# Attention and feed-forward block: parts of Q and K in two buffers, the second group's work and the loads at other places of the schedule

**Profiler page.** How to read it: one execution, slowest core, us unless ns; L and a number is a source line. 1 busy time by engine, 2 the same in 40 slices (tenths; PEclk the granted TensorE clock), 3 DMA queues, 4 the chain that set the end, 5 groups by cost and what they waited for, 6 DMA issues and landing times.

```text
span 280.6 us, 6337 instructions
## 1 busy us (share of the span) xinstructions
PE 244.8 (87%) x2424; PEld 225.3 (80%) x2424; DVE 193.9 (69%) x353; ACT 151.3 (54%) x297; POOL 142.6 (51%) x215
## 2 busy tenths in 40 slices
PE   6586958759687979999999999999989999999990
PEld 6485847658586979999989898899879889999980
DVE  2793455687657857585989698969887876654505
ACT  3642445662546465767485747565654655445430
POOL 7459564659175917573937474656637523112000
PEclk9979786987759979999999999999999999999996
DMA  6999441251322134113401440135010010010111
GB/s 196 322 225 354 124 134 61 76 135 37 95 67 69 41 96 107 29 40 96 134 1 55 118 127 9 49 87 136 2 39 4 0 41 1 2 37 2 37 37 37
DMA packets 23949, 22.88 MB, mean 82 GB/s; under 512 B 2928, under 2 KB 23664, under 8 KB 23920
## 3 DMA queue, kind: packets, MB, share of 16 engines
q1 hardware_dynamic: 23104, 22.29, 27.8%
q10 hardware_dynamic: 816, 0.20, 0.3%
HBM read 7.60 MB, written 2.10 MB: 35 GB/s over the span
## 4 chain that ended last, share of the span: by engine, by line
PE 54%; DVE 22%; issue 6%; POOL 5%; DMA 4%; SPq 4%; ACT 3%; ACTq 1%; DVEq 0%; POOLq 0%
PE p_y L812 14%; PE p_mm L742 5%; DVE row_max L650 5%; PE p_s L887 4%; PE p_g L742 4%; PE p_mm L744 4%; PE p_mm L743 4%; PE p_g L743 4%; PE p_g L744 4%; SPq L298 4%; PE p_st L776 3%; DVE spikes L610 3%; DMA Q<-parts 3%; DVE prob L701 2%; DVE qk_rest L675 2%
## 5 line engine op out<-in xcount | busy, mean ns | idle before, releaser
L650 DVE TENSOR_REDUCE row_max<-p_s 128x4 f32<-128x512 f32 x64 | 43.7, 683 | 34.7 <-PE p_s L887 34.6
L812 PE MATMUL p_y<-w_proj_raw,h_act 128*128 128x256 f32 x256 | 61.6, 384 | 0.0
L462 ACT ACTIVATE prob<-p_st 128x512 f32<-128x512 f32 x64 | 38.1, 596 | 28.4 <-PE p_st L776 23.6
L812 PEld LDWEIGHTS p_y<-w_proj_raw,h_act 128*128 128x128 f32 x256 | 46.2, 190 | 5.0
L742 PE MATMUL p_g<-x_hi,w_fc_hi 128*128 128x256 f32 x128 | 39.7, 310 | 0.0
L373 POOL TENSOR_SCALAR m_rest<-row_max 128x16 f32<-128x16 f32 x16 | 4.1, 254 | 69.1 <-DVE row_max L650 69.1
L383 POOL TENSOR_TENSOR prob<-prob 128x512 f16<-128x512 f32 x32 | 36.1, 1127 | 5.9 <-ACT prob L462 5.9
L743 PE MATMUL p_g<-x_lo,w_fc_hi 128*128 128x256 f32 x128 | 36.4, 284 | 0.0
L744 PE MATMUL p_g<-x_hi,w_fc_lo 128*128 128x256 f32 x128 | 36.3, 284 | 0.0
L887 PE MATMUL p_s<-K,Q 96*128 96x128 bf16 x256 | 28.0, 238 | 5.3 <-DMA Q<-parts 3.4
L509 ACT ACTIVATE h_act<-p_g 128x512 f32<-128x512 f32 x32 | 19.1, 595 | 21.5 <-PE p_g L744 20.9
(11 more groups left out here) (103 smaller groups left out, 606.6 us busy)
## 6 DMA issues: line engine op xcount, KB each, us to landing
K<-parts SPq DMA_DIRECT2D x48, 128.0 KB, 2.4
Q<-parts SPq DMA_DIRECT2D x48, 128.0 KB, 2.4
ctx_raw<-ctx_t SPq DMA_DIRECT2D x8, 256.0 KB, 2.7
out<-X SPq DMA_DIRECT2D x8, 256.0 KB, 2.1
X<-x SPq DMA_DIRECT2D x1, 1024.0 KB, 8.9
w_fc_raw<-wfc_t SPq DMA_DIRECT2D x1, 1024.0 KB, 6.6
w_proj_raw<-wproj_t SPq DMA_DIRECT2D x1, 1024.0 KB, 9.9
X<-x SPq DMA_DIRECT2D x1, 768.0 KB, 6.6
```

Source lines behind the costliest of these rows:

```text
L462: nc.scalar.activation(prob[:, i % PB, :], p_st[:, :], ACT.Exp, scale=SCALE).then_inc(exp_done, 1)
L650: nc.vector.tensor_reduce(row_max[:, n % 3, HQ * q:HQ * (q + 1)], p_s[:, :, :], AX.X, ALU.max).then_inc(max_done, 1)
L812: last = nc.tensor.matmul(p_y[:, k, :], h_act[:, buf, j, toks], W_raw["proj"][:, 2 * i + j, :], start=2 * i + j == 0 and k == 0, stop=2 * ...
```

**Timings so far.**

| quantity | value |
|---|---|
| time, median of three | 279.98 us |
| profiled execution | 282.42 us, span 280.6 us |
| granted TensorE clock, mean of the span | 0.93 |
| busy over the span: TensorE, VectorE, ScalarE, GpSimd | 244.8, 193.9, 151.3, 142.6 us |
| TensorE busy in the ten stretches of 10 us from 0 to 100 us | 7.06, 6.84, 7.36, 7.41, 8.27, 6.22, 8.98, 6.77, 8.43, 7.75 us |
| TensorE busy from 200 to 240 and from 240 us to the end | 38.18 and 33.33 us |
| the chain that ended last, by engine | TensorE 54%, VectorE 22%, issue 6%, GpSimd 5%, DMA 4%, SyncE's queue 4%, ScalarE 3% |

**Computes.**

```python
def layernorm(x):                       # eps 1e-5, over the last axis, no scale or shift
    return (x - mean(x)) / sqrt(var(x) + 1e-5)

def attention(q, k, v):                 # 16 heads of 16, S = 128
    Q, K, V = (heads(a @ w.T + b) for a, w, b in ((q, w_q, b_q), (k, w_k, b_k), (v, w_v, b_v)))
    attn = softmax(einsum('bhsd,bhtd->bhst', Q, K) / sqrt(16))
    return merge(einsum('bhst,bhtd->bhsd', attn, V)) @ w_o.T + b_o

def ffn(x):
    h = square(relu(x @ W_fc.T))
    y = h @ W_proj.T
    mem, spikes = 0, 0
    for _ in range(5):
        mem = 0.9 * mem + y - (mem > 1)
        spikes += (mem > 1)
    return spikes / 5

# x: 16 x 128 x 256, ctx: 16 x 128 x 256, W_fc: 1024 x 256, W_proj: 256 x 1024, all float32
x = x + attention(layernorm(x), ctx, ctx)
x = x + ffn(layernorm(x))
```

**Patch.**

- `parts` has two buffers, chosen by the group's parity, and the semaphores of the restackings are split in the same way.
- Some steps are issued at other quarters: `lead_at` takes a lead off a group's place. K and Q of the second group come three quarters sooner, its context two, V of the first group two. The two later steps of V's split on GpSimd and ScalarE come one quarter later. The first normalisations, the split of w_v and that of w_fc come sooner.
- x is loaded in four pieces; the two of the second half and w_proj are issued after the first restackings, and w_v before the second piece of x.
- For the first 24 quarters the scores alternate between two banks, `p_s` and `p_g`, which the feed-forward stage uses only from u = 18. Q of the first three groups goes to `p_y`, which is free at that time too.
- SyncE issues the DMA of the maxima, which ScalarE did. On GpSimd a quarter's `prob_lo` now comes before the split of the maxima.

```diff
     T_S1, T_MAX, T_MSPLIT, T_MT = -8, -7, -4, -3
     T_ST, T_PLO, T_PV, T_OEV, T_OT, T_OP = 0, 1, 2, 6, 7, 8
-    T_NORM1, T_CTX, T_XT = -20, -17, -18
+    T_NORM1, T_CTX, T_XT = -22, -17, -20
     T_QK = [-13, -14]
     T_V, T_XB = -10, -1
+
+    LEAD_CTX, LEAD_V, LEAD_QK = [0, 2], [2], [[0, 3], [0, 3]]
     T_DEV2, T_NORM2, T_XT2 = 13, 14, 16
     T_G = [18, 20, 22, 24]
     T_H = [21, 23, 25, 27]
     T_Y, T_LIF, T_FIN = 27, [29, 30, 31, 32, 33], 34
-    T_STATS1, T_DEV1, T_ONES, T_WO = [-17, -11, -10, -9], [-15, -8], [-10, -6], -2
-    STATS1 = [(GB, 2 * GB), (2 * GB, B // 2), (B // 2, B - GB), (B - GB, B)]
-    T_FC = 4
+    T_STATS1, T_DEV1, T_ONES, T_WV, T_WO = [-19, -11, 2, 5], [-17, -8, 6], [-10, -6], -16, -2
+    STATS1 = [(GB, 2 * GB), (2 * GB, B // 2), (B // 2, B - 2 * GB), (B - 2 * GB, B)]
+    DEV1 = [(GB, 2 * GB), (2 * GB, B // 2), (B // 2, B)]
+    T_X = [-2, 2]
+    T_PROJ = 6
+    T_FC = -4
     PLO_DVE = (0, 2)
     def plo_on_dve(i):
         return i % NQ in PLO_DVE
+
+    FILL = T_G[0] - T_S1 - 2
+    FILL_GROUPS = 3
     QUARTERS = range(min(T_NORM1, T_CTX), (G - 1) * GQ + T_FIN + 1)
...
     def group_at(u, start):
         return at(u, start, GQ, G)
+
+    def lead_at(u, start, lead):
+
+        for g in range(G):
+            if u == start + GQ * g - (lead[g] if g < len(lead) else 0):
+                return g
+        return None
...
-        parts = sb("parts", [P, KINDS, PARTS, C, GT], BF16)
+        parts = sb("parts", [P, 2, KINDS, PARTS, C, GT], BF16)
...
-            if g == 0 and kind == 0:
-                return p_g[:, m, :]
+            if kind == 0 and g < FILL_GROUPS:
+                return p_y[:, m, :]
             return p_mm[:, GT * m:GT * (m + 1)]
-
-        x_in = [sem("x_in_first"), sem("x_in_half"), sem("x_in_rest")]
+        def scores(i):
+
+            if i < FILL and i % 2:
+                return p_g[:, :, :].rearrange("p j (h s) -> p (j h) s", s=S)
+            return p_s[:, :, :]
+
+        def scores_read(i):
+
+            return i if i > FILL else i - 1
+
+
+        x_in = [sem("x_in_first"), sem("x_in_half"), sem("x_in_third"), sem("x_in_rest")]
...
             sp.dma_start(bias_qk[:, :], qk_bias).then_inc(bias_qk_in, 16)
+            load_w("v", wv_t)
             load_x(GB, B // 2, x_in[1])
-            load_w("v", wv_t)
             sp.dma_start(bias_v[:, :], b_v.partition_broadcast(P)).then_inc(bias_v_in, 16)
             sp.dma_start(bias_o[:, :], b_o.partition_broadcast(P)).then_inc(bias_o_in, 16)
-            load_x(B // 2, B, x_in[2])
             for u in QUARTERS:
+                n = batch_at(u, T_MT)
+                if n is not None:
+
+                    sp.wait_ge(mcopy_done, n + 1)
+                    g, k = divmod(n, GB)
+                    sp.dma_start(Q[ROWS:ROWS_M, g % QKB, :, S * k:S * (k + 1)], m_rows[:, n % 2, :])\
+                      .then_inc(mrow_in, 16)
                 for kind in range(KINDS):
-                    g = group_at(u, T_QK[kind] + 2)
+                    g = lead_at(u, T_QK[kind] + 2, LEAD_QK[kind])
                     if g is not None:
                         if g == QKB - 1:
...
                                     sp.dma_start(dst.rearrange("d (h m) t -> d h (m t)", m=C),
-                                                 parts[:, kind, part, :, :].rearrange("p m t -> p (m t)"))\
-                                        .then_inc(stacked[kind], 16)
-                g = group_at(u, T_CTX + 2)
+                                                 parts[:, g % 2, kind, part, :, :].rearrange("p m t -> p (m t)"))\
+                                        .then_inc(stacked[kind][g % 2], 16)
+                g = lead_at(u, T_CTX + 2, LEAD_CTX)
                 if g is not None and g + 1 < G:
                     load_ctx(g + 1)
                 if u == T_QK[0] + 2:
                     load_w("o", wo_t)
                     load_w("fc", wfc_t)
+                for i in range(2):
+                    if u == T_X[i]:
+                        load_x(B // 2 + 2 * GB * i, B // 2 + 2 * GB * (i + 1), x_in[2 + i])
+                if u == T_PROJ:
                     load_w("proj", wproj_t)
                 g = group_at(u, T_FIN)
...
             for u in QUARTERS:
+                i = quarter_at(u, T_PLO)
+                if i is not None and not plo_on_dve(i):
+
+                    pool.wait_ge(exp_done, i + 1)
+                    nc.gpsimd.tensor_tensor(prob_lo[:, i % PB, :], prob[:, i % PB, :], prob_hi[:, i % PB, :],
+                                            ALU.subtract).then_inc(plo_pool_done, 1)
...
-                g = group_at(u, T_V + 2)
+                g = lead_at(u, T_V + 3, LEAD_V)
                 if g is not None:
...
-                g = group_at(u, T_V + 4)
+                g = lead_at(u, T_V + 5, LEAD_V)
                 if g is not None:
...
-                    ones_of_k(1, (qk_c[0], 1))
+                    ones_of_k(1, (ctx_lo_done, 2))
...
-                    ones_of_k(2, (v_c, 1))
-                if u == T_DEV1[0]:
-                    pool.wait_ge(aggr1_done, 2 * GB)
-                    deviation(0, GB, 2 * GB, dev1_done)
-                if u == T_DEV1[1]:
...
-                    pool.wait_ge(aggr1_done, B)
-                    deviation(0, 2 * GB, B, dev1_done)
+                    ones_of_k(2, (qk_c[0], 2))
+                for i in range(len(DEV1)):
+                    if u == T_DEV1[i]:
+                        pool.wait_ge(aggr1_done, DEV1[i][1])
+                        deviation(0, DEV1[i][0], DEV1[i][1], dev1_done)
...
-                g = group_at(u, T_V + 3)
+                g = lead_at(u, T_V + 4, LEAD_V)
...
-                g = group_at(u, T_CTX)
+                g = lead_at(u, T_CTX, LEAD_CTX)
                 if g:
...
-                        if g:
-                            act.wait_ge(stacked[kind], 16 * BLOCKS * g)
+                        if g >= 2:
+                            act.wait_ge(stacked[kind][g % 2], 16 * BLOCKS * (g // 2))
                         for m in range(C):
-                            nc.scalar.activation(parts[:, kind, 0, m, :], p_qk(kind, g, m), ACT.Identity,
+                            nc.scalar.activation(parts[:, g % 2, kind, 0, m, :], p_qk(kind, g, m), ACT.Identity,
                                                  bias=bias_qk[:, C * kind + m:C * kind + m + 1]).then_inc(qk_a[kind], 1)
...
                     copy(m_rows[:, n % 2, :], p_t_bf[0:PARTS * H, 0:S]).then_inc(mcopy_done, 1)
-                    act.wait_ge(mcopy_done, n + 1)
-                    g, k = divmod(n, GB)
-                    act.dma_start(Q[ROWS:ROWS_M, g % QKB, :, S * k:S * (k + 1)], m_rows[:, n % 2, :])\
-                       .then_inc(mrow_in, 16)
...
                 g = group_at(u, T_NORM1)
                 if g is not None:
-                    act.wait_ge(dev1_done, min(g, 2) + 1)
+                    act.wait_ge(dev1_done, (1, 2, 3, 3, 4)[min(g, 4)])
                     if g:
                         act.wait_ge(xt_done, g)
...
                     dve.wait_ge(s_done, i + 1)
-                    nc.vector.tensor_reduce(row_max[:, n % 3, HQ * q:HQ * (q + 1)], p_s[:, :, :],
+                    nc.vector.tensor_reduce(row_max[:, n % 3, HQ * q:HQ * (q + 1)], scores(i),
                                             AX.X, ALU.max).then_inc(max_done, 1)
...
-                        dve.wait_ge(x_in[1 if i < 2 else 2], 16)
+                        dve.wait_ge(x_in[max(i, 1)], 16)
                         statistics(*STATS1[i])
-                        if i == 0:
-                            aggregate(GB, 2 * GB)
-                        if i == len(STATS1) - 1:
-                            aggregate(2 * GB, B)
+                        if i != 2:
+                            aggregate(*DEV1[min(i, 2)])
...
                             pe.wait_ge(w_lo_done["fc"], W_SLICES)
+                            pe.wait_ge(max_done, FILL)
                         if i == 0:
                             pe.wait_ge(xt2_lo, g + 1)
...
                             pe.wait_ge(w_in["proj"], 16)
+                            pe.wait_ge(qk_r[0], C * FILL_GROUPS)
                         if i == 0 and g:
                             pe.wait_ge(y_done, g)
...
                 for kind in range(KINDS):
-                    g = group_at(u, T_QK[kind])
+                    g = lead_at(u, T_QK[kind], LEAD_QK[kind])
                     if g is not None:
                         name = ("q", "k")[kind]
                         if g == 0:
                             pe.wait_ge(w_lo_done[name], 1)
                         pe.wait_ge((xt_lo_done, ctx_lo_done)[kind], g + 1)
                         src = ((xt_hi, xt_lo), (ctx_hi, ctx_lo))[kind]
-                        if g or kind:
+                        if kind == 1 or g >= FILL_GROUPS:
                             free(mm_reader)
+                        elif g:
+                            pe.wait_ge(qk_r[kind], C * g)
```

(49 more changed lines are left out.)

**Effect.** Slower: a run takes 1.1% more time than it did.

The changed kernel takes 282.62 us (median of 20 executions, 281.04 to 285.74), the kernel before 279.93 us (20 executions, 277.67 to 283.41). The ratio is 1.0113, with a 95% interval of 1.0083 to 1.0143: slower by about 1.1%, where 269 us was forecast.

What follows compares the result with a forecast made beforehand. The bound was taken to differ by stage: TensorE full from 140 to 200 us, but about 25 us of TensorE idle time in the first 100 us, where the change acts. 280 - 7 - 4 = 269 us, range 262 to 276.

Steps and rivals of the forecast that it cites:

- Nothing lost at the start: Up to the first scores: later loads of x and w_proj against a ScalarE hold, counted as zero change.
- The two amounts that the forecast did weigh: At the start: up to 2 us off the restackings' landing, against 1 to 2 us of hold on ScalarE.
- 7 us gained by doing K and Q of the second group before the first score: Second group: its products fill warm-up time, its restackings land sooner, its first scores come at 32 to 34 us.
- 4 us from the two banks, Q's own bank, V's later steps and the earlier splits of w_fc: Up to 100 us: fewer waits for row_max and early Q, m_rows sooner, w_fc's splits in the fill; 4 us gained.
- Little to be had where TensorE is full: From 140 to 200 us TensorE is busy 58.42 of 60 us, so reordering there is worth little.
- The strongest way against the forecast: Start: late x or context data hold TensorE before its first score, 5 us lost, 285 us; chance of slower 0.05.

Runs made afterwards that it cites:

- second trace of the kernel before: The kernel before the change, nothing altered, traced again later: 278.09 us, one execution, with a span of 276.3 us.

**Why the prediction was wrong.**

The forecast was 269 us, against 279.93 us before; the time is 282.62 us. The cause is two places in program order, which cost about the same. The first is the order of two steps on GpSimd. A small step whose input comes late, the deviation of the second group's x, was moved ahead of one whose input is ready, the first group's `ctx_lo`, which K's products on TensorE need. With this step alone put back the kernel took 278.16 us. The second is the order on TensorE: K and Q of the second group, and 80 warm-up products behind them, now stand ahead of the first score. With K and Q put back as well it took 273.91 us. The forecast rested on four steps.

**Nothing lost at the start: this failed, and it is the first of the two causes of the outcome.** The forecast weighed a normalisation that holds ScalarE for 1 to 2 us against 2 us gained by loading half of x and w_proj later, and counted zero. It did not look at GpSimd, where the deviation of the second group went to the quarter before the first group's `ctx_lo`. In the changed kernel GpSimd waits 5.11 us for the statistics of the second group's x, which lands at 10.3 us, while `ctx_lo` could have been made at about 6.3 us. TensorE waits 6.31 us for it, its granted clock is 0.53 between 10 and 20 us (0.83 before), and K, Q and a third of V of the first group run with their products 0.21 us apart instead of 0.12 us. With this one step put back behind `ctx_lo` and all the rest of the change kept, the kernel took 278.16 us in place of 282.62 us, and the ratio to the kernel before went from 1.0113 to 1.0014, with intervals that do not touch. With this one step put forward in the kernel before, and nothing else, it took 283.41 us, a ratio of 1.0239. The order of the loads, which could also have delayed x, is worth 0.7 us at the first score and left the time at 281.93 us.

The two amounts that the forecast did weigh were about right. With both harmful places put back, the last of the first restackings had been issued at 20.40 us where the first trace of the kernel before has 18.16 us (2.2 us later, 1 to 2 counted) and landed after 2.44 us in place of 5.06 us (2.6 us less, up to 2 counted), and the first score came at 22.93 us, between the 23.31 and 22.45 us of the two traces of the kernel before.

**7 us gained by doing K and Q of the second group before the first score: this failed with its sign, and it is the second cause.** The forecast called the time before the first score free, filled by warm-up products. It was free only for work whose inputs were there. The second group's products need a second `ctx_lo`, which comes after V of the first group has been read, at 20.2 us in the run with the deviation put back; 24 products, most of them at the low clock, and then the 80 warm-up products, which the change leaves behind them, put the first score at 29.11 us. With K and Q of the second group behind the first scores again it came at 22.93 us, with the restackings as the last thing waited for.

The gain at the second group's own scores did not come either. The forecast had its restackings landing at 32 to 34 us and its scores starting then. The last restacking was issued by 33.56 us, so by the median landing time of 2.6 us it was there at about 36 us (an estimate), and the scores came at 41.62 us with the lead and at 40.28 us without. The wait for the restackings was replaced by one of 2.81 us for the first batch's maxima on GpSimd, and V's products of the second group stand behind that.

With K and Q put back the kernel took 273.91 us in place of 278.16 us. Of the 6.2 us at the first score, 3.8 us are the warm-up products: with 8 of them in place of 80, and K and Q still ahead, the first score came at 25.32 us, and the time was 275.51 us. The times of 275.51 and 273.91 us are not told apart by their intervals, so what K and Q cost without the filler is not shown in the time, only at the first score.

**4 us from the two banks, Q's own bank, V's later steps and the earlier splits of w_fc: about right as a sum, not in its place.** The kernel with the change but without its two harmful places has a ratio of 0.9826 to the kernel before, which is 4.9 us of 279.9 us (interval 1.8 to 8.0 us). The forecast had all 4 us before 100 us. Against the second trace of the kernel before, 1.8 us come before the first product with w_proj (100.79 against 102.55 us) and 1.8 us behind it (three traces of the changed kernel and its variants take 171.9 to 172.0 us from there to the end, the two of the kernel before 173.7 and 173.8 us). That the sum came out is in part luck. Which of the parts brings how much was not separated: two buffers of parts, the later loads of x and w_proj, the banks and V's steps stand or fall together in these runs.

**Little to be had where TensorE is full: right.** It is busy 59.60 of 60 us from 140 to 200 us, 58.42 before.

The strongest way against the forecast had been named: a TensorE that must pass the second group's work before its first score, so that late x or context data hold everything, with 5 us lost at the start and no gain kept, 285 us. This is the second cause as it happened; the first came by another way, through a step on GpSimd. The loss at the first score was 10.4 us against the second trace of the kernel before (32.84 against 22.45 us), and 5.2 us came back before the first product with w_proj and 1.8 us after. So the measured outcome is the sum of two places in program order, a deviation ahead of `ctx_lo` (3.7 us of first score, 32.84 to 29.11) and the second group ahead of the first score (6.2 us, 29.11 to 22.93), less what the other parts gain. Taken out one after the other they brought 4.5 and 4.25 us in the medians, which come from different chips; by the ratios to the kernel before, each measured beside it, they brought 2.8 and 5.3 us. Taken out together, they turn a ratio of 1.0113 into 0.9826, which is what shows that they are the cause.

**What to carry to other kernels.**

When a step is moved forward on an in-order engine, list on that engine, and on every engine it touches, what now stands behind it, and ask when the moved step's inputs arrive: here one constant moved on GpSimd, an engine 51% busy and off the chain at that point, cost about 4 us (281.93 against 278.16 us on one chip). A gap on the busiest engine is free only for work whose inputs are there in the gap; compare their arrival with the end of the gap, and move the filler (here 80 warm-up products) with the wait that it fills. A change of many parts is best run with its parts alone: with two of its constants put back, and one memset with them, this one is a kernel of 273.91 us.

**What the runs showed of the hardware.**

- Two executions of the same kernel parted by 4.3 us before the feed-forward stage (first w_proj product at 106.89 and 102.55 us), with granted clocks of 0.68 and 0.77 from 60 to 80 us, and ran alike after it. A single trace of this kernel does not carry a difference of 1%.
- A TensorE idle for 6.31 us restarted at the low clock and stayed there for more than 5 us of dense products (0.21 us apart from 15.36 to 20.05 us), while the same products ran 0.12 us apart in the kernel before. Such a stretch does not always add to the delay: in the kernel before with the deviation alone moved, a first K product 5.35 us later (8.39 to 13.74 us) put the first score back by 6.15 us, but in the changed kernel one 6.23 us later (8.58 to 14.81 us) put it back by 3.73 us, because a later wait became shorter (3.24 us in place of 5.04 us) and the products behind it ran at the higher clock.
